# First tile's condition products: all four groups behind one wait, or group by group

## The chip, the cores and the metric

The kernel runs on one core of a Trainium2 chip. The metric is device time of one execution in microseconds (us); three timed executions of the kernel before took 454.15, 454.79 and 455.66 us, so the median is 454.79 us. TensorE is PE in the profile (PEld its weight loads), VectorE is DVE, ScalarE is ACT, GpSimd is POOL, and SP is the queue that starts most of the transfers.

## The reference

For 128 samples `x` of 32 x 256 the reference gathers a 32 x 32 condition matrix per sample, multiplies, runs a linear attention on the result, adds it to `x`, and follows with an adapted projection and a gated feed-forward block of which two in four hidden values are kept:

```
w = weights[conditions]                       # 128 matrices of 32 x 32
c = einsum('bct,bcd->bdt', x, w)              # the condition product
q, k, v = split(c @ W_qkv.T)                  # q, k = elu(.) + 1
out = q * cumsum(k * v) / (q * cumsum(k) + 1e-9)
x = x + out @ W_out.T * 16 ** -0.5
h = x @ W.T + scale * (x @ A[adapter].T) @ B[adapter].T
h = silu(h @ w_gate) * (h @ w_up)             # then the 2 largest of every 4 stay
x = x + h_sparse @ w_down
```

## The kernel before

The 4096 rows (128 samples by 32) are worked through in eight tiles of 512 rows. A tile is four groups (`GRP`) of 128 rows, and a group is four samples (`BPG`) of 32 rows. The engines have instruction streams that are written out by hand, one per engine, joined by semaphores; each engine takes its instructions strictly in the order written, so the order of the calls at the end of each engine's function is the order of the work.

The condition product of a tile is 16 matmuls of 128 x 128 in the trace: for each half `h` of the 256 columns and each of the four groups `g`, the rows `xrow[:, g]` are multiplied by `bdiag[:, g]`, a 128 x 128 matrix with the four samples' 32 x 32 matrices on its diagonal and zeros elsewhere (L342; the program holds eight matmuls, each of which the trace shows as two). For tiles 1 to 7 those matrices come through a gather of all samples into DRAM. For tile 0 a shortcut is taken. DVE computes row numbers (`first_rows`, L1095), POOL issues four indirect loads, one for each group, which bring 32 columns per row into `first_cond[:, g]` (L299), and DVE copies them onto the diagonals (`first_bdiag`, L1103): four copies, one for each sample position `j`, and each covers the same 32 x 32 block of all four groups at once (32 partitions x 128 elements). The four loads count up one semaphore, `first_cond_in`, and DVE waits until all four have landed. PE waits until all four copies are done.

Around this, at the start of the program:

- PE runs 24 idle matmuls on zeros (`keep_warm`, L328), then `cond(0)`, then the projections of the first tile, `project(0, ...)`: k0, v0, q0, k1, v1, q1, of six matmuls each. Then 42 more idle matmuls, and `out_proj(0)`.
- ACT casts the halves of the qkv weight (`split_weight(0)` and `(1)`, L569), then casts the two halves of the condition product (`cond_hi(0)`, L574), then the exponentials of `phi_terms` (L588, L589), with casts of other weights in between.
- DVE, after the row numbers, computes the low parts of the qkv weight (`split_weight(0)`, `(1)`, L798), then the diagonal copies, then the low parts of the condition product (`cond_lo(0)`, L803). From there it goes through the sums, scans and ratios of the attention, up to `attn_lo(0)` (L845), which `out_proj(0)` waits for.
- POOL issues the four loads, then the gather of all 128 samples (L304), then clears and fills `carry` (L309, L311).
- SP waits for the four loads (L267) before it starts the transfers of the next weights (L268 to L271), which ACT and DVE split later, then `xcol`.

`front_bank(0, name)` gives the PSUM bank of a product of tile 0. `cond0` and `cond1` have two banks of their own, in which group `g` fills columns 128g to 128g+127.

## Time and profile before

| | |
|---|---|
| timed executions, median (all) | 454.79 us (454.15, 454.79, 455.66) |
| profiled execution: first to last instruction | 454.7 us |
| PE busy | 441.4 us, 97% of the span |
| DVE busy | 414.2 us, 91% |
| ACT busy | 255.0 us, 56% |
| POOL busy | 6.6 us, 1% |
| PEclk by 40 slices | 9 tenths or full speed in all but the second and fourth (8 in the fourth slice) |

The profiled execution's span is 0.1 us from the median of the timed ones, so what is read in the trace can be set against the time directly. The span is cut into 40 slices on the page, of 11.4 us each; the first slices are the ones in which PE is not full, and the first slice has PE busy at 6 tenths and DVE at 2. The chain of work that ended last runs 88% on PE and 8% on DVE.

### The profile page before, as it was taken

Reading aid. Unit: us, or ns where it says so; the run is one execution under the profiler, and the core shown is the slowest. Engines: PE = TensorE matmul, PEld = TensorE weight load, DVE = VectorE, ACT = ScalarE, POOL = GpSimd, SP = SyncE. Lnnn points to the kernel's source line nnn. Section 1 sums busy time; section 2 is a strip of 40 time slices with the busy share of each in tenths; the row PEclk is TensorE's granted clock in tenths of the full one; section 3 lists DMA queues with packets and bytes.
Section 4 is the critical chain, followed back from the end, with each engine's and each line's share of the span. In section 5 each row is a group of like instructions: output and inputs, shape, how many; then the busy total and the mean of one; then the engine's idle time right before and its main releaser. Section 6 shows DMA issues by size and latency. Waiting matters only on the chain.

```text
span 454.7 us, 6095 instructions
## 1 busy us (share of the span) xinstructions
PE 441.4 (97%) x1961; PEld 348.9 (77%) x1963; DVE 414.2 (91%) x614; ACT 255.0 (56%) x382; POOL 6.6 (1%) x13
## 2 busy tenths in 40 slices
PE   6997999999999999999999999999999999999996
PEld 2745877788788787887878887887878887888875
DVE  2598699999999999999999899999999999998986
ACT  2456796546834746548645648349465468245331
POOL 5000000000000000000000000000000000000000
PEclk9898999999999999999999999999999999999999
DMA  5861100000310004000130004000130002000101
GB/s 142 292 225 46 53 2 0 1 0 1 96 48 1 0 0 144 0 0 0 49 95 0 0 0 144 0 0 0 45 99 0 0 0 92 0 1 0 46 2 46
DMA packets 16076, 19.02 MB, mean 42 GB/s; under 512 B 5265, under 2 KB 10961, under 8 KB 16065
## 3 DMA queue, kind: packets, MB, share of 16 engines
q1 hardware_dynamic: 15088, 17.44, 11.6%
q10 hardware_dynamic: 704, 0.85, 0.7%
q0 software_dynamic: 272, 0.59, 0.4%
q8 instruction: 6, 0.10, 0.1%
q14 instruction: 6, 0.04, 0.0%
HBM read 14.23 MB, written 4.65 MB: 42 GB/s over the span
## 4 chain that ended last, share of the span: by engine, by line
PE 88%; DVE 8%; issue 1%; DMA 1%; POOL 1%; ACT 1%; DVEq 0%
PE front_ps L319 10%; PE front_ps L320 9%; PE front_ps L321 9%; PE gate_ps L319 7%; PE gate_ps L321 7%; PE gate_ps L320 7%; PE up_ps L320 6%; PE up_ps L321 6%; PE up_ps L319 6%; PE down_ps L319 6%; PE down_ps L321 6%; PE down_ps L320 6%; PE front_ps L342 4%; POOL first_cond L299 1%; DVE hid L937 1%
## 5 line engine op out<-in xcount | busy, mean ns | idle before, releaser
L621 ACT ACTIVATE silu<-gate_ps 128x512 f32<-128x512 f32 x64 | 38.1, 596 | 28.3 <-PE gate_ps L321 27.4
L319 PE MATMUL gate_ps<-h_lo,gate_hi 128*128 128x512 f32 x128 | 51.9, 405 | 0.0
L321 PE MATMUL gate_ps<-h_hi,gate_hi 128*128 128x512 f32 x128 | 50.6, 395 | 0.0
L319 PE MATMUL up_ps<-h_lo,up_hi 128*128 128x512 f32 x128 | 50.6, 395 | 0.0
L321 PE MATMUL up_ps<-h_hi,up_hi 128*128 128x512 f32 x128 | 50.6, 395 | 0.0
L320 PE MATMUL up_ps<-h_hi,up_lo 128*128 128x512 f32 x128 | 50.6, 395 | 0.0
L320 PE MATMUL gate_ps<-h_hi,gate_lo 128*128 128x512 f32 x128 | 50.4, 394 | 0.0
L886 DVE TENSOR_TENSOR hid<-silu,up_ps 128x512 f32<-128x512 f32 x64 | 43.5, 680 | 6.9 <-PE up_ps L321 4.3
L319 PE MATMUL down_ps<-sparse_lo,wd_hi 128*128 128x512 f32 (+1 forms) x128 | 49.3, 385 | 0.0
L634 ACT CAST sparse_hi<-hid 128x1024 fp32r<-128x1024 f32 (+1 forms) x34 | 33.3, 1000 | 28.4 <-DVE hid L937 28.2
L321 PE MATMUL down_ps<-sparse_hi,wd_hi 128*128 128x512 f32 (+1 forms) x128 | 49.0, 383 | 0.0
L320 PE MATMUL down_ps<-sparse_hi,wd_lo 128*128 128x512 f32 (+1 forms) x128 | 48.9, 382 | 0.0
L944 DVE TENSOR_TENSOR sparse_lo<-hid,sparse_hi 128x1024 fp32r<-128x1024 f32 (+1 forms) x34 | 39.4, 1160 | 3.6 <-ACT sparse_hi L634 3.1
L626 ACT ACTIVATE mag<-hid 128x512 f32<-128x512 f32 x64 | 39.7, 629 | 2.1 <-DVE hid L886 1.2
L937 DVE SCALAR_TENSOR_TENSOR hid<-beats,hid 128x512 f32<-128x512 bf16 (+1 forms) x68 | 40.3, 654 | 0.2
L319 PE MATMUL front_ps<-xc_lo,qkv_hi 128*128 128x512 f32 x84 | 33.9, 403 | 0.0
L321 PE MATMUL front_ps<-xc_hi,qkv_hi 128*128 128x512 f32 x84 | 32.9, 391 | 0.0
L596 ACT ACTIVATE expo<-kcs,eps 128x512 f32<-128x512 f32 x16 | 11.5, 719 | 38.0 <-DVE kcs L828 38.0
L320 PE MATMUL front_ps<-xc_hi,qkv_lo 128*128 128x512 f32 x84 | 32.7, 390 | 0.0
L319 PEld LDWEIGHTS gate_ps<-h_lo,gate_hi 128*128 128x128 f32 x128 | 24.0, 188 | 7.7 <-ACT silu L621 2.7
L321 PEld LDWEIGHTS gate_ps<-h_hi,gate_hi 128*128 128x128 f32 x128 | 24.0, 188 | 5.9
L319 PEld LDWEIGHTS up_ps<-h_lo,up_hi 128*128 128x128 f32 x128 | 24.0, 188 | 5.9
(162 smaller groups left out, 937.7 us busy)
## 6 DMA issues: line engine op xcount, KB each, us to landing
xrow<-in_x_rows SPq DMA_DIRECT2D x8, 512.0 KB
xcol<-in_x_cols SPq DMA_DIRECT2D x8, 512.0 KB, 3.7
out_y<-y SPq DMA_DIRECT2D x7, 512.0 KB, 2.8
hid<-in_w_gate SPq DMA_DIRECT2D x1, 1024.0 KB, 4.9
hid<-in_w_up SPq DMA_DIRECT2D x1, 1024.0 KB, 7.1
mag<-in_w_qkv ACTq DMA_DIRECT2D x1, 768.0 KB, 5.0
mag<-in_w_down SPq DMA_DIRECT2D x1, 512.0 KB, 7.8
y<-in_w_down SPq DMA_DIRECT2D x1, 512.0 KB, 10.0
```

The source lines that it names most:

```text
L299: nc.gpsimd.indirect_dma_start(out=first_cond[:, grp], out_offset=None, in_=cond_w.rearrange("s (c d) -> (s c) d", d=C), in_offset=bass.In ...
L319: nc.tensor.matmul(ps, w_hi, v_lo, start=start and n == 0, stop=False)
L320: nc.tensor.matmul(ps, w_lo, v_hi, start=False, stop=False)
L321: last = nc.tensor.matmul(ps, w_hi, v_hi, start=False, stop=stop and n == len(terms) - 1)
L342: last = nc.tensor.matmul(front_bank(t, f"cond{h}")[:, P * g:P * (g + 1)], xrow[:, g, P * h:P * (h + 1)], bdiag[:, g, :], start=True, stop ...
L596: nc.scalar.activation(guess[:, d], kcs[:, d], ACT.Ln, bias=eps[:]).then_inc(ln_made, 1)
L621: nc.scalar.activation(silu[:, b % 2], gate_ps[b % 2][:], ACT.Silu).then_inc(silu_made, 1)
L626: nc.scalar.activation(mag[:, m, j], hid[:, m, j], ACT.Abs).then_inc(mag_made, 1)
L634: nc.scalar.copy(sparse_hi[:, pair, columns(c)], hid[:, m, pair, columns(c)]).then_inc(sparse_hi_made, 1)
L886: nc.vector.tensor_tensor(hid[:, m, j], silu[:, b % 2], up_ps[b % 2][:], ALU.mult).then_inc(hid_made, 1)
L937: nc.vector.scalar_tensor_tensor(hid[:, m, j, cols], rank, bound, hid[:, m, j, cols], op, ALU.mult).then_inc(sparse_made, 1)
L944: nc.vector.tensor_tensor(sparse_lo[:, pair, cols], hid[:, m, pair, cols], f32(sparse_hi[:, pair, cols]), ALU.subtract).then_inc(sparse_re ...
```

## The change

The loads of the first tile get a semaphore each, and the copies and the matmuls are written per group. `first_bdiag(g)` waits for load `g` alone and makes four copies of 32 x 32. DVE's order is changed so that the copies of group 0 stand ahead of `split_weight(0)`, those of group 1 ahead of `split_weight(1)`, and those of groups 2 and 3 behind it. PE's `first_cond_rows` replaces `cond(0)`: for each group it waits for that group's four copies, runs both halves, and, but for the last group, four idle matmuls; both halves are reported at the last group. The idle matmuls ahead of it are 13, not 24, and go to the bank of `q1`. SP waits for the four semaphores in turn.

```diff
-        first_cond_in = sem("first_cond_in")
+        first_cond_in = [sem(f"first_cond{g}_in") for g in range(GRP)]
...
-            sp.wait_ge(first_cond_in, 16 * GRP)
+            for g in range(GRP):
+                sp.wait_ge(first_cond_in[g], 16)
...
+            def first_cond_rows():
+
+                pe.wait_ge(xrow_in, 16)
+                for g in range(GRP):
+                    pe.wait_ge(first_bdiag_made, BPG * (g + 1))
+                    for h in range(KH):
+                        last = nc.tensor.matmul(front_bank(0, f"cond{h}")[:, P * g:P * (g + 1)],
+                                                xrow[:, g, P * h:P * (h + 1)], bdiag[:, g, :], start=True, stop=True)
+                        if g == GRP - 1:
+                            last.then_inc(front_made, 1)
+                    if g < GRP - 1:
+                        keep_warm(front_bank(0, "q1"), 4)
...
-            keep_warm(front_bank(0, "cond0"), 24)
-            cond(0)
+            keep_warm(front_bank(0, "q1"), 13)
+            first_cond_rows()
...
-            def first_bdiag():
-                dve.wait_ge(bdiag_zero, 1)
-                dve.wait_ge(first_cond_in, 16 * GRP)
+            def first_bdiag(g):
+                if g == 0:
+                    dve.wait_ge(bdiag_zero, 1)
+                dve.wait_ge(first_cond_in[g], 16)
                 for j in range(BPG):
                     own = slice(C * j, C * (j + 1))
-                    nc.vector.tensor_copy(bdiag[own, :, own], first_cond[own]).then_inc(first_bdiag_made, 1)
+                    nc.vector.tensor_copy(bdiag[own, g, own], first_cond[own, g]).then_inc(first_bdiag_made, 1)
...
+            first_bdiag(0)
             split_weight(0)
+            first_bdiag(1)
             split_weight(1)
-            first_bdiag()
+            first_bdiag(2)
+            first_bdiag(3)
             cond_lo(0)
```

On DVE, at the start of the program, the kernel before has this order (`qkv_lo` is the low part of the qkv weight, `xc_lo` that of the condition product):

```order
L1095 SCALAR_TENSOR_TENSOR frow<-fidx 128x4 [waits first_idx_in]
L798 TENSOR_TENSOR qkv_lo<-mag,qkv_hi 128x768 [waits w_hi_ready] x2
L1103 COPY bdiag<-first_cond 32x4x32 [waits first_cond_in,bdiag_zero]
L1103 COPY bdiag<-first_cond 32x4x32 x3
L803 TENSOR_TENSOR xc_lo<-front_ps,xc_hi 128x512 [waits xc_hi_made] x2
```

The changed kernel has this one at the same place:

```order
L1104 SCALAR_TENSOR_TENSOR frow<-fidx 128x4 [waits first_idx_in]
L1113 COPY bdiag<-first_cond 32x32 [waits first_cond0_in,bdiag_zero]
L1113 COPY bdiag<-first_cond 32x32 x3
L807 TENSOR_TENSOR qkv_lo<-mag,qkv_hi 128x768 [waits w_hi_ready]
L1113 COPY bdiag<-first_cond 32x32 [waits first_cond1_in]
L1113 COPY bdiag<-first_cond 32x32 x3
L807 TENSOR_TENSOR qkv_lo<-mag,qkv_hi 128x768 [waits w_hi_ready]
L1113 COPY bdiag<-first_cond 32x32 [waits first_cond2_in]
L1113 COPY bdiag<-first_cond 32x32 x3
L1113 COPY bdiag<-first_cond 32x32 [waits first_cond3_in]
L1113 COPY bdiag<-first_cond 32x32 x3
L812 TENSOR_TENSOR xc_lo<-front_ps,xc_hi 128x512 [waits xc_hi_made] x2
```

Four copies have become sixteen, and the two weight splits now stand behind the first and the second group's copies.

On PE, from the first idle matmul to the first projection, the kernel before has this (`idle` is the tile of zeros):

```order
L328 MATMUL front_ps<-idle 128x512 [waits idle_ready]
L328 MATMUL front_ps<-idle 128x512 x23
L342 MATMUL front_ps<-bdiag,xrow 128x128 [waits first_bdiag_made,xrow_in]
L342 MATMUL front_ps<-bdiag,xrow 128x128 x7
L319 MATMUL gate_ps<-xc_lo,qkv_hi 128x512 [waits front_freed,w_ready]
```

The changed kernel has this, of which the pattern of the second group stands once more for the third:

```order
L329 MATMUL down_ps<-idle 128x512 [waits idle_ready]
L329 MATMUL down_ps<-idle 128x512 x12
L337 MATMUL front_ps<-bdiag,xrow 128x128 [waits first_bdiag_made,xrow_in]
L337 MATMUL front_ps<-bdiag,xrow 128x128
L329 MATMUL down_ps<-idle 128x512 x4
L337 MATMUL front_ps<-bdiag,xrow 128x128 [waits first_bdiag_made]
L337 MATMUL front_ps<-bdiag,xrow 128x128
L329 MATMUL down_ps<-idle 128x512 x4
```

The one wait ahead of eight products has become four, with two products behind each and four idle matmuls between the groups.

## Rows read from the trace of the kernel before

**Rows 1.** Chain of waits, first tile's front: start us, us, what
```profile
7.14 2.60 DMA first_cond<-in_cond_w,frow
...
10.82 0.23 DVE bdiag L1103
11.19 3.67 PE front_ps L342 x16
14.88 0.60 ACT xc_hi L574
```

**Rows 2.** Timeline of POOL: start us, us, engine line op, tiles, idle before
```profile
7.14 1.25 POOL L299 DMA_INDIRECT first_cond<-in_cond_w,frow  x1 [0.31 <-issue]
8.70 0.95 POOL L304 DMA_INDIRECT hid<-in_cond_w,cidx  x1 [0.30 <-issue]
...
9.68 0.54 POOL L309 MEMSET carry<- 128x512 f32 x1
```

**Rows 3.** Indirect loads' DMA queue, 6.5:7.2 and 8.9:9.6 us: packets, MB, share
```profile
q0 software_dynamic: 64, 0.03, 16.1%
...
q0 software_dynamic: 32, 0.02, 13.5%
```

**Rows 4.** Timeline of DVE, and one tile's DVE copies (min/median/max ns)
```profile
2.79 0.16 DVE L1095 SCALAR_TENSOR_TENSOR frow<-fidx 128x4 int32<-128x4 int32 x1 [1.65 <-DMA fidx<-in_first_idx]
6.62 1.83 DVE L798 TENSOR_TENSOR qkv_lo<-mag,qkv_hi 128x768 fp32r<-128x768 f32 x2 [3.66 <-issue]
...
L1103 DVE COPY bdiag<-first_cond x4: 218/222/455, 9.8 to 10.8; 32x128 f32<-32x128 f32 x4
```

**Rows 5.** Timeline of PE and its weight loads around the idle matmuls
```profile
1.20 6.93 PE L328 MATMUL front_ps<-idle 128*128 128x512 bf16 x24 [1.20 <-DVE idle L1090]
...
4.52 3.12 PEld L328 LDWEIGHTS front_ps<-idle 128*128 128x128 bf16 x15 [0.20 <-issue]
```

**Rows 6.** By stretch: window, us, busy (count) of PE PEld DVE ACT POOL, PEclk, DMA
```profile
11.00:12.00 1.00, 0.81 (x4) 0.84 (x5) 0.05 (x1) 0.00 (x0) 0.00 (x0) 0.63 0.90 326
14.00:15.00 1.00, 1.00 (x7) 0.91 (x6) 0.53 (x1) 0.12 (x1) 0.00 (x0) 0.66 1.11 362
...
35.20:35.40 0.20, 0.20 (x1) 0.20 (x2) 0.20 (x2) 0.20 (x1) 0.00 (x0) 0.50 0.00 0
38.60:38.80 0.20, 0.20 (x2) 0.19 (x1) 0.00 (x0) 0.00 (x0) 0.00 (x0) 1.00 0.00 0
```

**Rows 7.** Chain of waits, the same 16 matmuls in tile 1
```profile
47.19 1.78 PE front_ps L342 x16
```

**Rows 8.** Timeline of ACT, first tile
```profile
13.22 0.59 ACT L574 CAST xc_hi<-front_ps 128x512 fp32r<-128x512 f32 x1 [5.89 <-PE front_ps L342]
17.74 0.59 ACT L589 ACTIVATE phi<-gate_ps 128x512 f32<-128x512 f32 x1
18.22 0.62 ACT L569 CAST wo_hi<-mag 128x512 fp32r<-128x512 f32 x1
```

**Rows 9.** Chain of waits, start and end of DVE's stretch in the first tile
```profile
18.36 0.69 DVE phi L809
...
34.37 0.61 DVE xc_lo L845
```

**Rows 10.** Timeline of PE, the output projection of the first tile
```profile
35.12 0.73 PE L319 MATMUL front_ps<-xc_lo,wo_hi 128*128 128x512 f32 x1 [2.00 <-DVE xc_lo L845]
36.50 0.63 PE L319 MATMUL front_ps<-xc_lo,wo_hi 128*128 128x512 f32 x1
36.92 0.63 PE L320 MATMUL front_ps<-xc_hi,wo_lo 128*128 128x512 f32 x1
39.30 0.39 PE L321 MATMUL front_ps<-xc_hi,wo_hi 128*128 128x512 f32 x1
```

**Rows 11.** The last weight transfer behind SP's wait: timeline, and us to landing
```profile
11.20 0.47 SPq L271 DMA_DIRECT2D mag<-in_lora_b  x1
...
mag<-in_lora_b SPq DMA_DIRECT2D x1, 128.0 KB, 4.2
```

More of the change, by code:

```diff
@@ L301, in _ @@
                     in_offset=bass.IndirectOffsetOnAxis(ap=frow[:, grp:grp + 1].bitcast(U32), axis=0),
-                ).then_inc(first_cond_in, 16)
+                ).then_inc(first_cond_in[grp], 16)
             pool.wait_ge(idx_in, 16)
@@ L328, in keep_warm @@
                     nc.tensor.matmul(ps, idle[:, 0:P], idle[:], start=True, stop=True)
+            def first_cond_rows():
[9 more added lines that the diff above has]
+                        keep_warm(front_bank(0, "q1"), 4)
             def cond(t):
                 pe.wait_ge(xrow_in, 16 * (t + 1))
-                if is_first(t):
-                    pe.wait_ge(first_bdiag_made, BPG)
-                else:
-                    pe.wait_ge(bdiag_in, 16 * BPG * t)
+                pe.wait_ge(bdiag_in, 16 * BPG * t)
                 for h in range(KH):
-                    if not is_first(t):
-                        pe.wait_ge(front_freed, freed(t - 1, f"out{KH - 1 - h}" if is_first(t - 1) else f"ada{h}"))
+                    pe.wait_ge(front_freed, freed(t - 1, f"out{KH - 1 - h}" if is_first(t - 1) else f"ada{h}"))
                     for g in range(GRP):
```

## The prediction

> **What bounds the kernel now.** I read the page first: PE is busy 97% of the span, and the slices in which it is not, but for the last, lie at the very start. So only work on the path through the first 47 us can move the end; after that PE is full, and whatever the front gains or loses is handed on whole. Then I read the chain of waits over the front. The fourth indirect load, issued by POOL from 7.14, lands at 7.14 + 2.60 = 9.74. The four copies end at 10.82 + 0.23 = 11.05, the 16 matmuls run 11.19 to 14.86, and ACT's second cast starts at 14.88 [rows 1]. That cast is the point from which I count: the rest of the first tile hangs on it. Behind it DVE has a closed stretch from 18.36 to 34.98 [rows 9], and the output projection follows at 35.12 after PE has idled 2.00 us [rows 10].
>
> The third view is the table by stretch, for the clock. In 11 to 12 us the granted clock averages 0.63 and in 14 to 15 us 0.66 [rows 6]; between the levels 0.5 and 1 that is a fall at about 11.3, as PE resumed after 3 us of standing still, and a return at about 14.7. So the 16 matmuls ran at the lower level (1.2 GHz): 3.67 / 16 = 0.23 us each [rows 1]. The same 16 in tile 1 take 1.78 us, 0.11 each, at the higher (2.4 GHz) [rows 7]. The output projection fell to 0.50 in the same way as it began, and is back at 1.00 in 38.6 to 38.8 [rows 6].
>
> **The change, part by part.**
>
> 1. The tail behind the last load. Before, all 16 matmul rows stand behind it; a product of the program is two rows of the trace. Now it is the last group's two products, four rows, cond0 ahead of cond1: 4 x 0.11 = 0.45 us at the higher level, 4 x 0.23 = 0.92 at the lower. Added are four idle matmuls behind each of groups 0 to 2: 4 x 0.21 = 0.83 (3.12 / 15 [rows 5]), or 4 x 0.42 = 1.7 at the lower level (36.92 - 36.50 [rows 10]).
>
> 2. DVE's copies. Four copies of 32x128 become sixteen of 32x32. No row has a 32x32 copy. From above it costs what 32x128 does, 0.222 us, and from below what the smallest DVE instruction does, 0.16 on 128x4 [rows 4]. The fixed part dominates, so I take 0.175, plus the 0.03 between two copies: 0.2 each, 0.82 a group, and the ends 0.76 to 1.0. All sixteen cost 3.3 where the four took 1.21.
>
> 3. DVE's new order. This is where the gain shrinks. Before, the two weight splits (1.83 for both, from 6.62 [rows 4]) filled time in which DVE waited for loads. Now the first split stands behind a wait for load 0. Loads 0 and 1 move their 64 packets only in 6.5 to 7.2, and load 3's last 32 packets, seen in 8.9 to 9.6, are followed by its landing at 9.74 [rows 1, 3], so I put load 0's landing at 7.25 and its first copy, 0.1 later as before, at 7.35 (7.2 to 7.55). From there DVE has no hole: copies to 8.17, split to 9.09, copies to 9.91, split to 10.83, copies of group 2 to 11.65, of group 3 to 12.47. The landing of load 3 at 9.74 no longer bounds anything; DVE does. One collision is in the trace: the first copy took 455 ns, 0.23 more than the rest, while POOL filled `carry` from 9.68 to 10.22 [rows 2, 4]. That fill now falls on the end of group 1's copies; I take half, 0.1. With the 0.14 from a copy's end to PE (11.05 to 11.19), group 3 is ready for PE at 12.7 instead of 11.19. Its bounds from the ends above are 12.2 and 13.7.
>
> 4. PE. A group with its idle matmuls holds PE for 0.45 + 0.83 = 1.28 us at the higher level and 2.6 at the lower. The 13 idle matmuls end near 5.7 (nine by 4.5, four more at 0.21, and the pipeline's end [rows 5]). Group 0 is ready at 8.17 + 0.14 = 8.3, group 1 at 10.05, group 2 at 11.9. Two courses of the clock have to be priced.
>    If it stays high, group 2 holds PE from 11.9 to 13.2; the idle matmuls, not the copies, end last there. Cond0 is done 0.22 later, at 13.4; ACT casts 0.2 after that (13.22 is 0.2 behind the eighth row, 11.19 + 8 x 0.23 [rows 1, 8]), and the second cast follows the first by 0.48 (17.74 to 18.22 [rows 8]), which covers cond1. That is 14.1 against 14.88: 0.8 gained.
>    If it falls while PE stands 2.6 us before group 0, as it did after 3.1 and 2.0 us [rows 6, 10], group 0 runs from 8.3 to 10.9 and group 1 begins at the lower level. PE is full from 8.3 on, as it was in the two low stretches of the trace when the clock came back. A low stretch as long as the first of those (11.3 to 14.7) would end at 11.7; one that ends earlier, at 11.3, lets group 1 finish at 12.4, group 2 at 13.7, and the second cast starts at 13.7 + 0.22 + 0.2 + 0.48 = 14.6, a gain of 0.3. With 11.7 it is 14.8, a gain of 0.1.
>    The stop before group 0 lies between the two after which the clock fell, so I take the second course as the likelier, and with the first at one chance in three 0.4 as the gain; the ends are 0.8 and 0.1.
>
> 5. What the gain meets later. ACT's cast of the next weight stands at 18.22, without a wait [rows 8]. It needs the four transfers behind SP's wait, of which the last is issued at 11.20 and lands 4.2 later, at 15.4 [rows 11]. SP still waits for the same last load, so 15.4 stays; moved forward by 0.4 the cast is at 17.8, covered by 2.4 us. With the cover gone it would cost what the gain exceeds 2.8. DVE's stretch from 18.36 to 34.98 moves as a block, and PE's 42 idle matmuls move with it, since they stand behind q1.
>
> 6. The output projection starts at 34.7 instead of 35.12. Its 12 matmuls take 0.42 each while the clock is low, from its start to about 38.5 [rows 6, 10]. If that fall stays, wherever in time it lies, the last matmul (39.30) moves by about the same 0.4, which is the value taken. If the fall no longer comes, the eight low ones are 0.2 shorter each: 1.6 us more. A later return of the clock would cost 0.2 for each matmul that it slows, at most 0.8 for the four that ran high.
>
> **Sum.** 0.4 from part 4, nothing from parts 5 and 6. The profiled execution's 454.7 less 0.4 is 454.3; that execution is within 0.1 of the median, 454.79, so 454.3 to 454.4 on the clock of the timed runs, and I predict 454.3.
>
> Here the Trainium skill speaks against the change. What the rows show is one copy stretched by 0.23 us under one POOL fill [rows 2, 4]. The page "SBUF — State Buffer", section "Who interferes with whom", says that DVE copies between SBUF tiles in the two-port modes and POOL instructions exclude each other: whoever comes first holds the shared ports for its whole instruction. By the trace's one case, part 3 stands as summed; by the page each group's copies may wait for a whole indirect load's issue, which is the first rival below. The stretched copy, which ends (9.8 + 0.455) just after the fill does (9.68 + 0.54), agrees with the page; whether issuing an indirect load counts as such an instruction no row here shows.
>
> **Rivals.**
>
> - Copies shut out by POOL. Group 0's first copy at 7.35 falls into the issue of load 3 (7.14 to 8.39) and starts 1.05 later [rows 2]. DVE has no hole afterwards, so group 2 is ready at 12.95 and, at the higher level by then, holds PE to 14.2; the second cast starts at 15.1, 0.2 later than before: 454.9. For it: the stretched copy. Against it: only a fill was seen to do so.
> - Slower: the idle matmuls at the lower clock. If the clock falls before group 0 and does not come back before group 3, groups 0 to 2 hold PE to 8.3 + 3 x 2.6 = 16.1, and with 0.46 for cond0, 0.2 and 0.48 the second cast starts at 17.3 against 14.88: 2.4 lost, 457.1. It decides once the clock returns after about 11.9: by then, in the sum of part 4, groups 0 and 1 have spent the gain. For it: the clock is likely low at group 0. Against it: PE is then full from 8.3, and full stretches brought it back in both cases of the trace.
> - A larger gain. The clock stays high through the groups and in the output projection too: 0.8 + 1.6 = 2.4, 452.3. For it: both falls came just as PE resumed, so a small shift may avoid one. Against it: the stop before the projection is the same 2.0 us.
> - The gain does not reach the end, since ACT's weight cast or a transfer that does not move holds DVE's stretch where it is: 454.7. Against it: the 2.4 us of cover in part 5.
>
> **How the numbers follow.** Forecast 0.45 (its own range 453.7 to 454.8), copies shut out 0.17, slower 0.13, larger gain 0.17, not reaching the end 0.08. A measurement of this kernel tells about 0.3%, 1.36 us, from no change. Faster than 453.43 is the larger gain, and a part of the forecast's chance (0.11), where a fall of the clock is avoided at one of its two places only: 0.28 together. Slower than 456.15 is the slower rival and 0.05 of the shut-out copies, where the clock is low as well: 0.18. The same is the rest, 0.54. The range from 452.2 to 456.3 leaves out the slower rival's worst and little else.
>
> **What would show it.** In the changed kernel's trace: the first 32x32 copy at 7.2 to 7.55 (8.4 would be the first rival); 0.16 to 0.22 us for such a copy; DVE without a hole from there to the last copy at 12.2 to 13.7, with load 3 landed well before; idle matmuls of group 2 that end after that copy; the granted clock at 0.5 from about 8.3 and back at 1 before 12 (0.5 through 14 us is the slower rival, 1 throughout the larger gain's first half); the second cast of the condition product at 14.1 to 14.8; and the output projection earlier by the same amount as that cast. The prediction is wrong if the last copy ends before 11.5, if the clock in the output projection stays high, or if the second cast moves by more than a microsecond.

## The result, and the profile after

The changed kernel takes 458.59 us (median of 7 executions, 456.93 to 459.28) against 454.79 for the kernel before, timed beside it (7 executions, 453.97 to 456.03). The ratio is 1.0079, 95% interval 1.0058 to 1.0101: slower by 0.8%, where 454.3 was forecast and the range ended at 456.3.

The profiled execution spans 457.5 us; it is one of the seven and its time is 459.28, 1.8 us more than its span. In every execution of this study the two differ by 1.76 to 1.90 us. So the sentence in the section on time and profile that sets the span beside the median does not hold: by this difference the profiled execution of before, with a span of 454.7, took an estimated 456.5, more than any of the seven timed here. From the pair of profiles 2.8 us are to be explained (457.5 - 454.7); the other 1.0 of the medians' 3.8 is that before's profile lay 1.7 above its median and after's 0.7 above its own.

The chain of waits over the front of the first tile in the changed kernel (start in us, length in us, what), which answers to [rows 1]:

```profile
2.97 5.23 DMA first_cond<-in_cond_w,frow
...
8.30 0.20 DVE bdiag L1113
...
8.53 0.70 DVE bdiag L1113
...
9.26 0.57 DVE bdiag L1113
...
9.87 0.19 DVE bdiag L1113
...
10.19 1.20 PE front_ps L337 x4
11.39 1.71 PE down_ps L329 x4
13.09 0.85 PE front_ps L337 x4
13.95 1.46 PE down_ps L329 x4
15.40 0.44 PE front_ps L337 x4
15.85 0.86 PE down_ps L329 x4
16.71 0.23 PE front_ps L337 x2
...
16.97 0.59 ACT xc_hi L583
```

Load 0 lands at 2.97 + 5.23 = 8.20. Group 0's four copies follow, two of them three to four times as long as the others. From 10.19 to 16.95 nothing but PE is on the path: the products of the groups (`front_ps`) and the idle matmuls (`down_ps`) take turns, and the idle ones alone hold 1.71 + 1.46 + 0.86 = 4.0 us. ACT's casts start at 16.97; the second follows 0.48 later, at 17.45, where it stood at 14.88 before.

The queue of the indirect loads, in 6.5 to 7, 7 to 7.5, 7.5 to 8 and 8.5 to 9 us (packets, MB, share of 16 engines), which answers to [rows 3]:

```profile
q0 software_dynamic: 56, 0.03, 19.3%
...
q0 software_dynamic: 39, 0.02, 17.2%
...
q0 software_dynamic: 1, 0.00, 0.1%
...
q0 software_dynamic: 32, 0.02, 15.8%
```

56 + 39 + 1 = 96 packets are the 32 of each of loads 0, 1 and 2. In other windows 61 of them move in 6.5 to 7.25 and 35 in 7.25 to 7.75, so loads 0 and 1 move first and load 2 right behind them. POOL issued the three at 2.97, 4.37 and 5.62, and by the trace's times from issue to landing (5.2, 4.0, 2.9 and, for load 3, 2.2 us) they land close together, at about 8.2, 8.4 and 8.5; load 3 follows at about 9.1. The landing of load 0 comes about 1 us after those first packets.

The timeline of POOL at the time of the long copies (answers to [rows 2]):

```profile
6.87 0.94 POOL L300 DMA_INDIRECT first_cond<-in_cond_w,frow  x1 [0.31 <-issue]
8.29 0.94 POOL L305 DMA_INDIRECT hid<-in_cond_w,cidx  x1 [0.48 <-DMA cidx<-in_cond_idx]
...
9.26 0.54 POOL L310 MEMSET carry<- 128x512 f32 x1
```

The 0.70 us copy ends at 9.23, exactly where POOL's issue of the gather of all samples ends (8.29 + 0.94). The 0.57 us copy, from 9.26, ends at 9.83, just behind the fill of `carry` (9.26 + 0.54 = 9.80). The first copy, from 8.30, took only 0.20 although the gather's issue had begun at 8.29.

The timeline of DVE over the same stretch (answers to [rows 4]):

```profile
8.30 1.75 DVE L1113 COPY bdiag<-first_cond 32x32 f32<-32x32 f32 x4 [5.61 <-DMA first_cond<-in_cond_w,frow]
10.08 0.96 DVE L807 TENSOR_TENSOR qkv_lo<-mag,qkv_hi 128x768 fp32r<-128x768 f32 x1
10.95 0.78 DVE L1113 COPY bdiag<-first_cond 32x32 f32<-32x32 f32 x4
11.76 0.96 DVE L807 TENSOR_TENSOR qkv_lo<-mag,qkv_hi 128x768 fp32r<-128x768 f32 x1
12.63 1.59 DVE L1113 COPY bdiag<-first_cond 32x32 f32<-32x32 f32 x8
```

There is no hole after 8.30, as forecast, but the last copy ends at 14.22; in the kernel before it ended at 11.05. An undisturbed group takes 0.78, group 0 took 1.75. The minimum, median and maximum of the sixteen copies, in ns:

```profile
L1113 DVE COPY bdiag<-first_cond x16: 161/172/705, 8.3 to 14.0; 32x32 f32<-32x32 f32 x16
```

The clock by stretch (window, its length, busy time and count of PE, PEld, DVE, ACT and POOL, the granted share of TensorE's clock, share of DMA, GB/s), which answers to [rows 6]:

```profile
8.00:9.00 1.00, 0.00 (x0) 0.00 (x0) 0.67 (x2) 0.00 (x0) 0.71 (x1) 0.60 0.08 16
9.00:10.00 1.00, 0.00 (x0) 0.00 (x0) 0.94 (x3) 0.00 (x0) 0.92 (x4) 0.50 0.12 20
...
14.00:15.00 1.00, 1.00 (x3) 0.30 (x2) 0.20 (x2) 0.00 (x0) 0.00 (x0) 0.50 1.07 350
15.00:16.00 1.00, 1.00 (x8) 0.82 (x7) 0.00 (x0) 0.00 (x0) 0.00 (x0) 0.99 1.05 379
```

A share of 0.60 in the window from 8 to 9 is a fall at about 8.2, two microseconds before PE resumed; 0.50 up to 15 and 0.99 from there is a return at about 15.0. Groups 0 and 1 and nearly all the idle matmuls behind them ran at 1.2 GHz. PE's own timeline shows the stop, and the output projection further on (answers to [rows 5, 10]):

```profile
1.20 4.73 PE L329 MATMUL down_ps<-idle 128*128 128x512 bf16 x13 [1.20 <-DVE idle L1099]
10.19 1.20 PE L337 MATMUL front_ps<-bdiag,xrow 128*128 128x128 f32 x4 [4.26 <-DVE bdiag L1113]
...
37.95 0.47 PE L320 MATMUL front_ps<-xc_lo,wo_hi 128*128 128x512 f32 x1 [2.00 <-DVE xc_lo L854]
```

PE stood 4.26 us, from 5.93 to 10.19. The projection starts at 37.95 against 35.12, 2.83 later, and the span is 2.8 longer: what the front loses is handed on whole, as the first part of the prediction said. Of the 2.83, 2.57 are there at the second cast (17.45 - 14.88). The other 0.26 fits the reporting of both halves of the product at the last group: the two casts now follow each other and the first projection starts behind both, at 18.43, where before's first projections ran between the casts' results. No run tests it by itself.

### The profile page after: what moved, and what is told of

Same layout as the page of the kernel before. It is cut to its first block, busy times and chain, and to the rows that moved or that the text cites. A ratio compares the mean times of both kernels' runs of the same rounds, so it can differ in the third digit from the quotient of the medians.

```text
span 457.5 us, 6111 instructions
## 1 busy us (share of the span) xinstructions
PE 442.4 (97%) x1962; PEld 348.9 (76%) x1964; DVE 416.5 (91%) x626; ACT 254.8 (56%) x382; POOL 6.3 (1%) x13
## 4 chain that ended last, share of the span: by engine, by line
PE 89%; DVE 8%; DMA 2%; issue 1%; ACT 1%; DVEq 0%
PE front_ps L320 10%; PE front_ps L322 9%; PE front_ps L321 9%; PE gate_ps L320 7%; PE gate_ps L322 7%; PE gate_ps L321 7%; PE up_ps L321 6%; PE up_ps L322 6%; PE up_ps L320 6%; PE down_ps L320 6%; PE down_ps L322 6%; PE down_ps L321 6%; PE front_ps L351 3%; DMA first_cond<-in_cond_w,frow 1%; PE down_ps L329 1%
## 5 line engine op out<-in xcount | busy, mean ns | idle before, releaser
L583 ACT CAST xc_hi<-front_ps 128x512 fp32r<-128x512 f32 x16 | 9.3, 587 | 35.8 <-PE front_ps L351 26.3
```

The lines of the kernel that those rows point to most:

```text
L583: nc.scalar.copy(xc_hi[:, h], front_bank(t, f"cond{h}")).then_inc(xc_hi_made, 1)
```

## The experiments

Theories of why the changed kernel is slower: **DVE's part** (sixteen copies, and those that wait for a load ahead of the splits, so the last copy is late); **POOL** (its instructions shut out group 0's copies); **the idle matmuls between groups** (at 1.2 GHz they hold PE longer than the copies take); **the clock** (13 idle matmuls ahead instead of 24 leave PE standing so long that it falls early). Each of the twelve kernels below was timed in five rounds beside the kernel before, and none leaves out any work. "Casts from" is the start of ACT's first cast in the profiled execution (13.22 in before); the second starts 0.48 later, or 0.9 to 1.7 later where the products run half by half (dve_only and the kernels made from before).

| kernel | median us (executions) | before, beside it | ratio, 95% | casts from |
|---|---|---|---|---|
| changed kernel | 458.59 (7) | 454.79 | 1.0079, 1.0058 to 1.0101 | 16.97 |
| dve_only | 458.71 (6) | 455.55 | 1.0070, 1.0048 to 1.0091 | 16.33 |
| pe_only | 459.72 (6) | 455.55 | 1.0090, 1.0070 to 1.0109 | 18.16 |
| no_fill | 457.22 (12) | 455.55 | 1.0037, 1.0021 to 1.0052 | 15.20 |
| no_lock | 457.58 (12) | 455.55 | 1.0035, 1.0012 to 1.0058 | 15.77 |
| splits_first | 457.34 (12) | 456.04 | 1.0027, 1.0012 to 1.0043 | 16.16 |
| act_copies | 457.26 (12) | 456.04 | 1.0018, 0.9999 to 1.0036 | 15.07 |
| after_kw33 | 457.40 (12) | 456.04 | 1.0024, 1.0007 to 1.0040 | 14.81 |
| after_hot | 456.66 (12) | 454.65 | 1.0035, 1.0018 to 1.0052 | 14.83 |
| before_kw36 | 454.84 (12) | 456.04 | 0.9978, 0.9962 to 0.9995 | 13.18 |
| before_hot | 453.22 (12) | 454.65 | 0.9976, 0.9961 to 0.9990 | 12.06 |
| best_all | 453.11 (12) | 454.65 | 0.9967, 0.9950 to 0.9985 | 12.28 |
| best_grp | 452.76 (12) | 454.65 | 0.9955, 0.9933 to 0.9977 | 12.28 |

Below, medians are compared by their ratios, since before itself lay at other medians beside other kernels. A "mean clock" is the granted share over a whole execution, rounded to 0.001.

### dve_only: DVE's new order, PE as before

```diff
-            keep_warm(front_bank(0, "q1"), 13)
+            keep_warm(front_bank(0, "q1"), 24)
...
-                    pe.wait_ge(first_bdiag_made, BPG * (g + 1))
...
+                pe.wait_ge(first_bdiag_made, BPG * GRP)
```

No idle matmuls stand between the groups, and the products run half by half behind all sixteen copies.

> DVE's part of the change alone: per-group semaphores, sixteen copies, splits behind the first groups' copies; PE as before, 24 idle matmuls and then all products behind all copies. Theory D (DVE's new order and copies, shut out by POOL, end at 14.2 instead of 11.05): the 16 rows run from 14.4 at 0.23, second cast at about 18.0, time about 458.0 (3.2 over the kernel before), or 456.1 if the clock is high then. Theory F (PE's part is what costs): near the kernel before, 454.8.

In the timeline of PE the products of this kernel are one row:

```profile
14.24 3.75 PE L337 MATMUL front_ps<-bdiag,xrow 128*128 128x128 f32 x16 [5.45 <-DVE bdiag L1110]
```

DVE's part alone moves them from 11.19 to 14.24 and the second cast to 18.03, as expected. PE stood 5.45 us ahead of them in spite of 24 idle matmuls, and the clock was low from about 12.6 to 19.4, so this kernel pays for the clock too. Its time is that of the whole change.

### pe_only: PE's new order, DVE as before

```diff
-            first_bdiag(0)
             split_weight(0)
-            first_bdiag(1)
             split_weight(1)
-            first_bdiag(2)
-            first_bdiag(3)
+            first_bdiag()
```

Only the calls are shown. The copies are the four of 32x128 again, behind all four loads, and PE keeps 13 idle matmuls ahead and four between groups.

> PE's part of the change alone: 13 idle matmuls ahead, groups in turn with four idle matmuls between them; DVE as before, splits first and then four copies for all groups, last at 11.05 us. Theory F: PE starts at 11.2 at the lower clock, a group and its idle matmuls hold it 2.6 us until the clock returns at about 14.7, second cast at about 17.7, time about 457.6. Theory D: PE's part costs at most the idle matmuls at the higher clock, 3 x 0.83 = 2.5, less the faster products, second cast no later than 15.5, time 455.4 or less.

The timeline of PE, first and last group:

```profile
11.44 1.20 PE L337 MATMUL front_ps<-bdiag,xrow 128*128 128x128 f32 x4 [4.96 <-DVE bdiag L1113]
12.43 1.91 PE L329 MATMUL down_ps<-idle 128*128 128x512 bf16 x4
...
17.74 0.61 PE L337 MATMUL front_ps<-bdiag,xrow 128*128 128x128 f32 x4
```

All copies are done before PE starts, so only PE's own work lies between 11.44 and ACT's first cast at 18.16: 6.7 us, where the 16 matmuls took 3.67 without idle ones [rows 1]. The clock was low from about 9.3 to 16.1. PE's half, too, costs by itself what the whole change costs. The halves don't add up: in the changed kernel PE's idle matmuls begin at 11.39, before the last copy ends at 14.22, so they lie beside DVE's delays.

### no_fill: no idle matmuls between the groups

```diff
-                    if g < GRP - 1:
-                        keep_warm(front_bank(0, "q1"), 4)
```

> The changed kernel without the twelve idle matmuls between the groups. Theory F (the idle matmuls, run at the lower clock, hold PE between the groups): DVE's copies stay as in the changed kernel, last copy at about 14.2 us; PE takes group 3 at 14.4, four rows at 0.23, and ACT's second cast of the condition product comes at about 15.5 instead of 17.46; time about 456.6, 2 us below the changed kernel and still over the kernel before. Theory D (DVE alone sets the end, through its order and its copies): the cast moves by less than 0.5, time about 458.4.

The casts came 1.8 us earlier and the ratio fell from 1.0079 to 1.0037, about 1.9 us, as the theory of the idle matmuls had forecast. But the two are not the same microseconds. The table by stretch and, in a second fence, the last matmul of the output projection show it:

```profile
10.00:11.00 1.00, 0.76 (x3) 0.79 (x4) 0.97 (x2) 0.00 (x0) 0.04 (x1) 0.50 0.74 180
...
19.00:20.00 1.00, 1.00 (x4) 0.81 (x3) 0.00 (x0) 0.40 (x1) 0.00 (x0) 0.50 0.77 311
20.00:21.00 1.00, 1.00 (x5) 0.80 (x5) 0.28 (x1) 1.00 (x3) 0.00 (x0) 0.93 1.01 406
```

```profile
40.08 0.39 PE L322 MATMUL front_ps<-xc_hi,wo_hi 128*128 128x512 f32 x1
```

The clock stayed low to about 20, through the first projections (0.43 each instead of 0.23), and of the 1.8 us only 0.49 were left where the output projection starts (37.46 against 37.95). The rest of the shorter span (455.4 against 457.5) comes from the projection itself: here it ran at the higher clock throughout, and its last matmul starts at 40.08, where it starts at 41.97 in the changed kernel, which had a low stretch there. No execution had a mean clock above 0.989. So, in these profiles, the front without the idle matmuls had less to wait for and a longer low stretch, and one took back most of the other.

### no_lock: POOL kept away from the copies

```diff
+            nc.gpsimd.memset(carry[:], 1.0).then_inc(tables_ready, 1)
...
+            pool.wait_ge(first_bdiag_made, BPG * GRP)
...
-            nc.gpsimd.memset(carry[:], 1.0).then_inc(tables_ready, 1)
```

POOL makes its fills ahead of the loads, and issues the gather of all samples behind the sixteen copies.

> The changed kernel with nothing running on POOL beside the copies: POOL's fills of carry and eps stand ahead of the four loads, and the gather of all samples waits until the sixteen copies are done. Theory P (POOL shuts out the copies): group 0's four copies take about 0.8 us instead of 1.75 and end at about 9.1, all copies end near 13.3 instead of 14.2; with PE starting 0.9 earlier the clock may return one stretch earlier too, second cast between 15.0 and 16.6, time about 457. Without P: the slow copies stay slow (0.7 and 0.57 us) and the cast at 17.4, 458.6. The later gather delays the next weights by about 5 us, which had over 10 us of cover.

The timeline of DVE and, in a second fence, the sixteen copies' durations:

```profile
8.62 0.78 DVE L1113 COPY bdiag<-first_cond 32x32 f32<-32x32 f32 x4 [5.34 <-DMA first_cond<-in_cond_w,frow]
```

```profile
L1113 DVE COPY bdiag<-first_cond x16: 162/172/177, 8.6 to 13.4; 32x32 f32<-32x32 f32 x16
```

All sixteen are alike and group 0 takes 0.78 instead of 1.75, so POOL's two instructions were the cause of the long copies. The casts came 1.2 us earlier; the clock's low stretch was shorter too (about 10.8 to 14.2), so the 1.2 is not the copies' alone. By the ratios half of the loss went, but the two intervals (1.0012 to 1.0058, 1.0058 to 1.0101) touch.

### splits_first: both weight splits ahead of all copies

```diff
-            first_bdiag(0)
             split_weight(0)
-            first_bdiag(1)
             split_weight(1)
-            first_bdiag(2)
-            first_bdiag(3)
+            for g in range(GRP):
+                first_bdiag(g)
```

> The changed kernel with DVE's old order: both weight splits first, then the copies of groups 0 to 3, each behind its own load. Theory O (the new order on DVE is what costs): the last copy ends at about 12.4 us instead of 14.2, PE follows, second cast about 1.8 earlier, time about 456.8. Theory F (the idle matmuls at the lower clock hold PE, the copies are waited for only at group 0): group 0 is ready at about 10 us as in the changed kernel, second cast at 17 to 17.5, time about 458.4.

The timeline of DVE:

```profile
6.33 1.83 DVE L807 TENSOR_TENSOR qkv_lo<-mag,qkv_hi 128x768 fp32r<-128x768 f32 x2 [2.73 <-ACT qkv_hi L578]
8.07 4.16 DVE L1113 COPY bdiag<-first_cond 32x32 f32<-32x32 f32 x16
```

The splits fit into the wait for load 0, as in the kernel before, and the last copy ends at 12.23 instead of 14.22. The sixteen copies run as one block without a wait: by 8.07 load 0 is there, and loads 1 to 3 are each there before their turn. Three of the copies are stretched by POOL here as well, the longest to 603 ns. The idle matmuls at 1.2 GHz then end last (casts from 16.16), and the ratio is 1.0027. The result lies between the two theories: the second cast came 0.8 us earlier, not 1.8. So the place of the splits is a part of the loss, not all of it.

### act_copies: the copies on ACT

```diff
+                    nc.scalar.copy(bdiag[own, g, own], first_cond[own, g]).then_inc(first_bdiag_made, 1)
...
-                    nc.vector.tensor_copy(bdiag[own, g, own], first_cond[own, g]).then_inc(first_bdiag_made, 1)
```

> The changed kernel with the sixteen copies on ACT, which has nothing to do between its cast of the qkv weight (7.5 us) and the condition product; DVE keeps only the two weight splits. Theory P (POOL shuts out DVE's copies, not ACT's): no copy over 0.3 us, group 0 done about 9.2, the last about 12; loads 0 to 2 landing together at 8.2 to 8.5 seen directly. PE begins about 0.9 earlier; with the idle matmuls still there, second cast at 15 to 16.5, time about 457. If ACT's copies are stretched as DVE's were, POOL is not the cause, and the time stays near 458.5.

ACT's timeline:

```profile
7.89 3.83 ACT L772 COPY bdiag<-first_cond 32x32 f32<-32x32 f32 x16 [0.91 <-DMA first_cond<-in_cond_w,frow]
```

ACT's copies take 213 to 218 ns each, while POOL issues loads and the gather and makes its fills beside them: POOL does not stretch them. The casts start at 15.07. The interval (0.9999 to 1.0036) no longer tells the kernel from before. The edit also takes the copies out of DVE's order, so the gain is not POOL's part alone.

### after_kw33 and after_hot: the clock held up to the groups

```diff
-            keep_warm(front_bank(0, "q1"), 13)
+            keep_warm(front_bank(0, "q1"), 33)
```

after_hot is the same without the four idle matmuls between groups.

> The changed kernel with 33 idle matmuls ahead of group 0 instead of 13, so that PE does not stand still before it; the order on DVE and the idle matmuls between the groups as in the changed kernel. Theory C (what PE's part costs is the lower clock, which the long stop before group 0 brings): the clock is at the higher level when group 0 comes, a group with its idle matmuls holds PE 1.3 us, second cast of the condition product at about 15.8 us instead of 17.46, time 2 us below the changed kernel, about 456.6. If the clock falls all the same: no change, 458.6. The copies on DVE stay at 14.2 us for the last in both.

> The changed kernel with 33 idle matmuls ahead of group 0 and none between the groups: what is left is DVE's order and the sixteen copies. If the idle matmuls between the groups cost something at the higher clock too (group 2's end after group 3's copies): second cast about 0.5 us earlier than with them, time about 0.5 below after_kw33, 456.9 against 456.0 for the kernel before. If they are needed to hold the clock while PE waits for DVE: it falls in the groups or behind them, mean granted clock 0.99, and the time is that of no_fill or 457.5 and more.

In after_kw33's timeline of PE the idle matmuls run up to group 0:

```profile
1.20 9.06 PE L329 MATMUL down_ps<-idle 128*128 128x512 bf16 x33 [1.20 <-DVE idle L1099]
10.10 0.61 PE L337 MATMUL front_ps<-bdiag,xrow 128*128 128x128 f32 x4
...
14.39 0.61 PE L337 MATMUL front_ps<-bdiag,xrow 128*128 128x128 f32 x4
```

The clock was at 1.00 through the front and the casts start at 14.81, 2.2 us earlier than in the changed kernel. Yet the kernel is still slower than before: group 2's copies end at 12.9, the last at 13.74, and the idle matmuls behind group 2 hold the last group to 14.39. after_hot's casts start at 14.83 although its last copy ended half a microsecond later, at 14.25, so at 2.4 GHz the idle matmuls between groups cost about 0.5. But without them the clock fell behind the groups in the profiled execution (low from about 15.5 to 22.3; first exponential at 19.22, 17.93 in after_kw33). By the mean clock eight of after_hot's twelve executions had a low stretch somewhere, and nine of after_kw33's. Neither kernel is faster than before. after_kw33 differs from the changed kernel by 20 idle matmuls alone, and the intervals of the two ratios lie apart (1.0007 to 1.0040, 1.0058 to 1.0101): the stop before group 0, with the clock that falls in it, costs about 0.55%, or 2.5 us.

### before_kw36 and before_hot: the kernel before, with the clock held

```diff
-            keep_warm(front_bank(0, "cond0"), 24)
+            keep_warm(front_bank(0, "cond0"), 36)
...
-            keep_warm(front_bank(0, "out0"), 42)
+            keep_warm(front_bank(0, "out0"), 50)
```

before_kw36 has only the first of the two edits; both diffs are against the kernel before.

> The kernel before with 36 idle matmuls ahead of the condition products instead of 24, nothing else. Theory C: PE no longer stands still for 3 us, the 16 rows run at the higher clock in every execution (1.8 us instead of 3.67), second cast at about 13.2; the mean granted clock rises to 0.996 or more; time about 1 us below the kernel before, 454.5 against 455.5, less than the 1.9 of the profiled execution since some executions of the kernel before keep the clock already. If the clock doesn't matter there: 455.5. If the idle matmuls run on past the copies: later by as much.

> The kernel before with 36 idle matmuls ahead of the condition products instead of 24, and 50 instead of 42 ahead of the output projection; nothing else. If both falls of the clock came from PE's two stops: mean granted clock 1.0 in nearly every execution, time as the fastest executions of the kernel before, 453.8, about 2 us (0.45%) below its median. If the second fall has another cause: as before_kw36, 454.9.

before_hot's timeline of PE, the products and the output projection (answers to [rows 1, 10]):

```profile
10.89 2.02 PE L342 MATMUL front_ps<-bdiag,xrow 128*128 128x128 f32 x16 [0.43 <-DVE bdiag L1103]
...
33.19 0.47 PE L319 MATMUL front_ps<-xc_lo,wo_hi 128*128 128x512 f32 x1 [0.27 <-DVE xc_lo L845]
33.50 0.39 PE L320 MATMUL front_ps<-xc_hi,wo_lo 128*128 128x512 f32 x1
```

In before_hot PE stands 0.43 and 0.27 us instead of 3 and 2.0. The 16 matmuls take 2.02 instead of 3.67, the second cast starts at 12.95, and the projection at 33.19 instead of 35.12. All twelve executions of before_hot had a mean clock of 1.000, and all lay between 452.93 and 453.62 us; the kernel before, beside it, has low stretches in some executions and none in others (below). before_kw36 kept the clock through the condition products but, in the profiled execution, lost it at the output projection, behind a stop of 2.49 us; six of its twelve had a mean clock of 1.000 and six of 0.996.

### best_all and best_grp: what was learned, put together

best_all is before_hot with 34 idle matmuls ahead, POOL's fills first, and the four copies shared by DVE and ACT. best_grp is the changed kernel, in short:

```diff
-            keep_warm(front_bank(0, "q1"), 13)
+            keep_warm(front_bank(0, "q1"), 32)
...
-                        keep_warm(front_bank(0, "q1"), 4)
...
+                    nc.scalar.copy(bdiag[own, g, own], first_cond[own, g]).then_inc(first_bdiag_act, 1)
...
-                for j in range(BPG):
+                for j in range(BPG // 2):
```

In best_grp the splits stand first, each group's four copies are two on DVE and two on ACT, POOL's fills come first, and 50 idle matmuls lead to the projection.

> The kernel before, clock held as in before_hot (34 and 50 idle matmuls), with POOL's fills ahead of the loads and the four copies of all groups shared out, two on DVE and two on ACT. Copies done about 0.5 us after the last landing instead of 1.2, second cast about 0.7 earlier than in before_hot, time 453.1.

> The idea of the change with its costs taken out: a semaphore for each load and products group by group, but both weight splits ahead of DVE's copies, the copies shared out between DVE (two of a group) and ACT (two), POOL's fills ahead of the loads, no idle matmuls between groups, the clock held as in before_hot (32 and 50). Loads 0 to 2 land together near 8.3 and load 3 about 1 us later, so the last group's copies end about 0.5 after it and only four rows follow: second cast about 0.6 to 0.9 us earlier than in best_all, time 452.5. If DVE's shared copies are still shut out by POOL's issue of load 3 and the gather: no better than best_all, 453.1 or later.

best_grp's timeline of PE:

```profile
1.20 9.48 PE L330 MATMUL down_ps<-idle 128*128 128x512 bf16 x32 [1.20 <-DVE idle L1105]
10.52 1.95 PE L339 MATMUL front_ps<-bdiag,xrow 128*128 128x128 f32 x16
```

best_grp has the lowest median: 0.45% below before (interval 0.23% to 0.67%), and below the changed kernel by more than 1%, with intervals far apart. But in this profile its products run as one block behind the idle matmuls, since its last copy had ended at 10.20. So it does not show that working group by group gains anything. before_hot, which holds the clock and does nothing else, is already 0.24% below before, and its interval (0.9961 to 0.9990) overlaps best_grp's, so the 0.46 us between the two is not shown.

best_all took the 453.1 us that was expected, but not by the expected path: its second cast came at 13.18, 0.2 later than before_hot's instead of 0.7 earlier. Its 34 idle matmuls ended later than before_hot's 36 (10.15 us long against 9.26), and the products waited for them, to 11.19, with the copies done at 10.49. best_grp's second cast was 0.4 earlier than best_all's, where 0.6 to 0.9 was expected, and two idle matmuls fewer stand ahead of it, so that difference does not show the worth of the groups either.

## Why the prediction was wrong

**The cost at one clock.** The start of the second cast, in four profiled executions:

| front | clock fell before the last products | clock high throughout |
|---|---|---|
| as before | 14.88 (before) | 12.95 (before_hot) |
| as changed | 17.45 (changed kernel) | 15.29 (after_kw33) |

The second casts of the right column and two more lie in these rows of ACT (before_hot, before_kw36, after_kw33, after_hot; in the last two the second cast starts 0.48 after the start shown):

```profile
12.95 0.58 ACT L574 CAST xc_hi<-front_ps 128x512 fp32r<-128x512 f32 x1 [0.31 <-PE front_ps L342]
...
14.07 0.59 ACT L574 CAST xc_hi<-front_ps 128x512 fp32r<-128x512 f32 x1 [0.31 <-PE front_ps L342]
...
14.81 1.07 ACT L583 CAST xc_hi<-front_ps 128x512 fp32r<-128x512 f32 x2 [7.61 <-PE front_ps L337]
...
14.83 1.07 ACT L581 CAST xc_hi<-front_ps 128x512 fp32r<-128x512 f32 x2 [7.38 <-PE front_ps L337]
```

The change costs 2.57 us in one column and 2.34 in the other, but the second pair is not of like executions: the input of the row numbers landed at 3.45 in after_kw33 and at 2.72 in before_hot. In before_kw36 it landed at 3.38, and after_kw33's cast is 1.22 later than that one; in after_hot it landed at 2.47, and its cast is 2.36 later than before_hot's. So at the high clock the profiles give 1.2 to 2.4 us. The timed executions agree: at a mean clock of 1.000 after_hot took 455.35 us (4 executions) and before, beside it, 453.32 (7); no_lock 455.01 (3) against 453.26 (2); after_kw33 455.68 (3) against 454.30 (3). That is 1.4 to 2.0 us, from kernels close to the changed one, since none of its own executions was at 1.000. The rest of the medians' 3.8, an estimated 1.8 to 2.4 us, is the clock, and the 2.5 of after_kw33 lies close. It is low for longer and more often: the seven executions of the changed kernel have mean clocks of 0.989 (three), 0.993 (three) and 0.996 (one), where the 35 of before beside before_hot have 0.992 (nine), 0.996 (19) and 1.000 (seven), at 456.21, 454.59 and 453.32 us on average.

**Part 1** had the prices right (0.44 and 0.85 us for a group, 0.86 and 1.71 for four idle matmuls, against 0.45, 0.92, 0.83 and 1.7), but not what stands behind the last copy: it ended at 14.22, and PE came to the last group only at 16.71. **Part 5** held: the cast of the next weight (21.06) did not wait for its transfer. In **part 2** the copy was right: 172 ns against 175.

**Part 3 failed in two sizes.** Load 0 was put at 7.25, because its packets were seen before 7.2 [rows 3]; it landed at 8.20. The packets' end in the queue was not yet the landing. And loads 0 to 2 landed within about 0.3 us, so a semaphore for each of them told hardly more than one for the three; even in the profiles where load 2 came 0.9 us or more behind load 0 (after_kw33, splits_first, act_copies) no copy of groups 1 or 2 waited for its load. And the collision with POOL was taken as 0.1; it cost 0.97 (1.75 - 0.78). With 0.95 for the first copy (8.30 against 7.35) these come to 1.9 and more than explain that the last copy ended 1.75 later than forecast (14.22 against 12.47); the splits and copies were a little shorter than summed.

The rival **copies shut out by POOL** therefore had the right mechanism, with another instruction at work. The issue of load 3 was over (7.81) before load 0 landed; it was the gather's issue and the fill that held the copies. This agrees with the rule of the Trainium skill, "SBUF — State Buffer", section "Who interferes with whom", that a DVE copy in a two-port mode and a POOL instruction exclude each other for a whole instruction: both long copies end with POOL's instruction, to 0.03 us. The first copy, which began 0.01 after the gather's issue and was not held, does not fit "a whole instruction"; spans on POOL are rough in this profile. The trace adds what no row showed ahead, that the issue of an indirect load holds a copy. In after_kw33, where the loads were issued later, it was the issue of load 3 itself (7.83 to 8.78) that held one, from 8.35 to 8.77.

**Part 4 failed at the return of the clock**, the largest of the errors. The forecast took a low stretch of 3.4 us from before's row [rows 6], counted it from the moment PE resumes (8.3), and had the clock back by 11.7. In the trace the clock did fall at about 8.2, but PE resumed only at 10.19, and the clock was low to about 15.0: 6.8 us instead of 3.4, and 4.8 us after PE had resumed; in pe_only it was 4.7 (11.44 to 16.1), in before 3.5 (11.19 to 14.7). One low stretch of one execution does not give the length of the next. The argument against the **slower rival**, that PE is full from 8.3, fell with the landing and the lock. That rival has the right place: PE, not the copies, held the second cast, forecast at 17.3 and measured at 17.45. It was given 0.13. That the figure fits so well is partly luck: it had PE begin at 8.3 and all three groups at the low clock (7.8 us), where PE began at 10.19 and needed 6.5, since the clock was back for group 2.

It is not the only cause, though. With the clock high throughout, the forecast was a second cast at 14.1 and a gain of 0.8; after_kw33 shows 15.29 and after_hot, without idle matmuls between the groups, 15.31. There the late copies of part 3 are the loss, 1.2 us against the forecast, and the clock adds 2.2 more (17.45 against 15.29). The sign was wrong at this level too, and the forecast's own figures could have told it: its 14.1 at the high clock was set against 14.88, a cast behind products at the low clock. With before's products at 1.78 us [rows 7] instead of 3.67, the cast it replaces would have been near 13.0 (12.95 in before_hot), and 14.1 a loss of 1.1.

**Part 6** held in its main point: the projection moved by what the cast moved (2.83 and, with the second half's 0.26, the same), and its low stretch came again, but later: the first four matmuls ran high, and the stretch from about 38.9 to 42.3 was low.

**The sum** compared a span with times. It took the profiled execution's 454.7 for one at the median, where 1.8 us lie around the span. So the row that every step was counted from, 14.88 with its low clock, was that of an execution slower than most; of before's executions beside before_hot, seven of 35 had a mean clock of 1.000. By the right base the forecast would have been 456.1 for such an execution, and the slower rival 458.9, where the changed kernel's profiled execution took 459.28.

What stays open: how much of the 1.4 to 2.0 us at one clock is POOL's lock and how much the late landing, since no_lock had only three executions at that clock; why load 0, issued at 2.97, moves no packet before 6.5 and lands only at 8.20, which no run tests; and whether products by groups bring anything where the clock is high and no idle matmuls stand in their way to the end, which best_grp does not show.

## What to carry to other kernels

Before a wait for several transfers is split, look at when each is there for the waiting engine: here three of four landed within about 0.3 us, and for almost nothing four copies became sixteen and the splits of a weight went behind a load. Idle matmuls that are to hold the clock have to reach to the work that they are for, as in before_hot. The shortened row ahead let the clock fall here, and those between the groups took 0.43 us each while it was low, 0.21 at the high clock. And compare a span with spans: what lies around it, and which of the kernel's executions was profiled, were here as large as the effect in question.

## What the runs showed of the hardware

- In the changed kernel a DVE copy beside the issue of an indirect load on POOL took 705 ns, and one beside a fill of 128x512 took 575, against a median of 172; ACT's copies under the same POOL instructions took 213 to 218 (act_copies).
- It goes the other way as well. Issues of an indirect load that overlap DVE's weight split take between 1.02 (before_hot) and 1.57 us (splits_first), 1.25 in before [rows 2]; with no split beside them, in the changed kernel and no_lock, the second to fourth take 0.94. The timeline of POOL in splits_first:

```profile
5.28 0.94 POOL L300 DMA_INDIRECT first_cond<-in_cond_w,frow  x1 [0.30 <-issue]
6.53 1.57 POOL L300 DMA_INDIRECT first_cond<-in_cond_w,frow  x1 [0.30 <-issue]
```

  The same page and section of the Trainium skill has this rule too: a DVE instruction with two inputs in SBUF contends with a POOL instruction that reads SBUF. The numbers agree with it: the split is such an instruction, and the issue takes its row numbers from `frow`.
- The same kernel keeps its clock in some executions and loses it in others (before: mean clock 0.992, 0.996 or 1.000).
- The row numbers' input landed between 2.47 and 3.45 us in these profiles. Load 0's landing did not follow it: 8.20 in the changed kernel (input at 2.50) and 8.05 in after_kw33 (input at 3.45). Load 3's did: about 9.1 and 10.2.
